# Placing the pieces of the next chunk's front end, and where five decay tiles live, in a selective-scan plus mixture-of-experts kernel

### Which function is being tuned?

```python
x = x + attn(layernorm(x)); x = x + ffn(layernorm(x))

def attn(hs):                                        # D_INNER 512, D_STATE 16
    x, z = split(einsum('bld,ed->bel', hs, in_proj_w))
    x = silu(causal_conv1d(x, conv_w, conv_b))       # depthwise, 4 taps
    for r in (1, 2):
        dt, B, C = split(einsum('bdl,kd->bkl', x, xr_proj_w), [16, 32])
        delta = softplus(dtr_proj_w @ dt + dtr_proj_b)
        h[t] = exp(delta[t] * A) * h[t-1] + delta[t] * x[t] * B[t]
        y_r[t] = sum_n(h[t] * C[t]) + D_r * x[t]
    return ((y_1 - y_2) * silu(z)) @ out_proj_w.T

def ffn(x):                                          # HIDDEN 512, 8 experts, top 2
    t = x * rsqrt(mean(x * x) + eps) * norm_weight
    c = combine(top_k(t @ gate_w.T, 2))
    return x + sum_e c[:, e] * (gelu(t @ W1[e].T + b1[e]) @ W2[e].T + b2[e])
```

### What does the change do?

The decay tiles are numbered 0 to 127 in a chunk. Five of them (23, 27, 28, 31 and 123) go to two new SBUF tiles instead of the three PSUM tiles, and ScalarE makes them earlier: in units 4, 6 and 29 it makes one decay beyond the next unit's first three, in unit 5 two. The units of the next chunk's front end change as well: hn from 10 to 8, the x blocks from 11, 12, 15, 16 to 10, 12, 16, 20, SiLU from 18 to 22, the x projection from 19 to 23 (and the store of its rows, one unit behind it), and two softplus pieces from 15 and 22 to 18 and 19. The number of instructions of each kind stays as it is. `place_loop`, which gives PSUM banks to these pieces, runs on the new numbers, so bank numbers may change too.

```diff
--- before.py
+++ after.py
@@ -40,7 +40,8 @@
 ON_POOL = [un for un in range(UNITS) if un not in ON_DVE]
 NBANK = 4
 DBANKS = 3
-DA_BANK = [i % DBANKS for i in range(TILES - 2)] + [0, 1]
+SPARES = 2
+AHEAD = {4: 1, 5: 2, 6: 1, 29: 1}
 LN_EPS = 1e-5
 RMS_EPS = 1e-6
 N_FRONT, N_WEIGHTS = 3, 15
@@ -57,14 +58,28 @@
 LN2_AT, YBAR_AT, T_AT, LOGITS_AT, TOP_AT, COMB_AT, ACC_AT, CT_AT, B2_AT = 4, 6, 7, 8, 9, 10, 10, 11, 12
 ZSILU_AT = 6
 FFN_AT = 8
-LN_AT, XLN_AT, HN_AT = 0, 3, 10
-X_AT = (11, 12, 15, 16)
+LN_AT, XLN_AT, HN_AT = 0, 3, 8
+X_AT = (10, 12, 16, 20)
 LOAD_AT = 15
-SILU_AT, XP_AT = 18, 19
-DT_AT = {2: (1, 0), 7: (1, 1), 10: (2, 0), 14: (2, 1), 15: (3, 0), 22: (3, 1), 26: (0, 0), 30: (0, 1)}
+SILU_AT, XP_AT = 22, 23
+DT_AT = {2: (1, 0), 7: (1, 1), 10: (2, 0), 14: (2, 1), 18: (3, 0), 19: (3, 1), 26: (0, 0), 30: (0, 1)}
 SCAN0 = NG * UG
 NSUM0 = RING
 CARRIED = FFN_AT // UE
+
+
+def decay_slots():
+
+    spare = {NG * (un + 2) - 1 + n: DBANKS + n for un, ahead in AHEAD.items() for n in range(ahead)}
+    assert (TILES - len(spare)) % DBANKS == 0
+    slots, turn = [], 0
+    for i in range(TILES):
+        slots.append(spare[i] if i in spare else turn % DBANKS)
+        turn += i not in spare
+    return slots
+
+
+DA_SLOT = decay_slots()
 KEPT0 = UNITS
 
 
@@ -234,6 +249,7 @@
         w2_tail = ring[:].rearrange("p a b -> p (a b)")[:, 0:(E + 2) * HB * DM].rearrange("p (e h) -> p e h", e=E + 2)
 
         dA = [ctx.enter_context(nc.psum_tensor(f"dA{i}", [P, T], F32)) for i in range(DBANKS)]
+        dA += [sb(f"dA_spare{i}", [P, T]) for i in range(SPARES)]
         bank = [ctx.enter_context(nc.psum_tensor(f"bank{i}", [P, T], F32)) for i in range(NBANK)]
         ybank = ctx.enter_context(nc.psum_tensor("ybank", [P, T], F32))
 
@@ -716,10 +732,10 @@
                     if jj == 0:
                         rep_ready(act, c, un)
                     before = i - 1
-                    while DA_BANK[before] != DA_BANK[i]:
+                    while DA_SLOT[before % TILES] != DA_SLOT[i] and before > i - DBANKS - 2 * SPARES:
                         before -= 1
                     act.wait_ge(scan_done, SCAN0 + TILES * c + before + 1)
-                    act.activation(dA[DA_BANK[i]][:, :], rep[:, un // UG % 2, jj, 0, :], ACT.Exp,
+                    act.activation(dA[DA_SLOT[i]][:, :], rep[:, un // UG % 2, jj, 0, :], ACT.Exp,
                                    scale=Asc[:, a:a + 1]).then_inc(dA_done, 1)
 
             def first_act(name, g, ph):
@@ -798,9 +814,11 @@
                     ph = loop_phase(c)
                     chain = Chain(act, act_step, pre_steps + c * ACT_STEPS)
                     for un in range(UNITS):
-                        pu, nxt, nun = UNITS * k + un, c + (un + 1) // UNITS, (un + 1) % UNITS
-                        decay(c, NG * un + DBANKS, NG - DBANKS)
-                        decay(nxt, NG * nun, DBANKS)
+                        pu = UNITS * k + un
+                        first = NG * un + DBANKS + AHEAD.get(un - 1, 0)
+                        end = NG * (un + 1) + DBANKS + AHEAD.get(un, 0)
+                        decay(c, first, min(end, TILES) - first)
+                        decay(c + 1, 0, max(end - TILES, 0))
                         keep_last(cc, pu)
                         if un - 1 in DT_AT:
                             q, br = DT_AT[un - 1]
@@ -913,7 +931,7 @@
                     i = NG * un + jj
                     s = states(pu, jj)[:, 0, :]
                     dve.wait_ge(dA_done, TILES * c + i + 1)
-                    dve.tensor_tensor_scan(s, dA[DA_BANK[i]][:, :], s, h[:, k, i:i + 1], ALU.mult,
+                    dve.tensor_tensor_scan(s, dA[DA_SLOT[i]][:, :], s, h[:, k, i:i + 1], ALU.mult,
                                            ALU.add).then_inc(scan_done, 1)
 
             def gated(c, k, q, chain):
```

### What did one profiled run look like?

One profiled execution on the slowest core, in us unless ns is written; L12 is line 12 of the kernel. 1 busy time (PEld: TensorE's weight loads), 2 busy tenths in 40 slices (PEclk: granted clock), 3 DMA queues, 4 the chain that ended last, 5 costly groups with the idle time before them and its releaser, 6 DMA issues.

```text
span 4401.6 us, 54242 instructions
## 1 busy us (share of the span) xinstructions
PE 3777.9 (86%) x13386; PEld 1900.8 (43%) x13386; DVE 3716.9 (84%) x4111; ACT 3082.9 (70%) x4793; POOL 3628.4 (82%) x1676
## 2 busy tenths in 40 slices
PE   5888888888888888888888888888888988888989
PEld 2444444444434434444444444344343444434456
DVE  6798988979889898988989898898988889898851
ACT  4777767677677767777677776777777776777753
POOL 4888888988888888888889888898888888888840
PEclk8899998989899889989889998998989988898999
DMA  5354444535445363453635444453544545354450
GB/s 144 101 131 110 120 116 120 140 101 136 106 107 144 103 153 101 116 130 97 150 105 139 103 111 123 124 139 104 133 108 115 124 113 143 101 128 118 105 174 5
DMA packets 210633, 521.88 MB, mean 119 GB/s; under 512 B 45914, under 2 KB 73186, under 8 KB 210116
## 3 DMA queue, kind: packets, MB, share of 16 engines
q1 hardware_dynamic: 209860, 516.58, 46.2%
q10 hardware_dynamic: 384, 1.05, 0.1%
HBM read 235.26 MB, written 11.67 MB: 56 GB/s over the span
## 4 chain that ended last, share of the span: by engine, by line
PE 45%; DVE 21%; issue 18%; ACT 11%; SPq 2%; DMA 1%; DVEq 1%; POOL 0%; ACTq 0%; POOLq 0%
PE bank L482 13%; PE bank L473 13%; DVE ring L916 11%; PE ybank L455 5%; PE bank L517 3%; PE bank L427 2%; PE bank L419 2%; DVE bank L878 2%; ACT dA L722 2%; DVE ring L899 2%; SPq L1234 2%; DVE acc L944 2%; ACT g L735 1%; PE bank L436 1%; PE bank L465 1%
## 5 line engine op out<-in xcount | busy, mean ns | idle before, releaser
L916 DVE TENSOR_TENSOR_SCAN ring<-dA,h,ring 128x512 f32<-128x512 f32 x2048 | 2485.1, 1265 | 461.3 <-ACT dA L722 437.8
L1126 POOL TENSOR_TENSOR ring<-ring,BC 128x1024 f32<-128x1024 f32 x1024 | 2218.3, 2183 | 518.0 <-DVE ring L916 517.8
L722 ACT ACTIVATE dA<-rep,Asc 128x512 f32<-128x512 f32 x2051 | 1364.5, 686 | 640.1 <-DVE ring L916 595.7
L1114 POOL TENSOR_TENSOR ring<-rep,BC 128x2048 f32<-128x2048 f32 x289 | 1310.2, 4534 | 66.4 <-DMA BC<-bc_rows 49.6
L482 PE MATMUL bank<-w2b,g 128*128 128x256 f32 x4128 | 1111.8, 430 | 161.7 <-ACT g L735 67.2
L473 PE MATMUL bank<-tT,w1b 128*128 128x512 f32 x2064 | 1041.5, 646 | 115.7 <-DVE u L881 57.7
L482 PEld LDWEIGHTS bank<-w2b,g 128*128 128x128 f32 x4128 | 879.2, 218 | 494.2 <-issue 261.4
L473 PEld LDWEIGHTS bank<-tT,w1b 128*128 128x128 f32 x2064 | 392.6, 203 | 745.9 <-issue 612.7
L455 PE MATMUL ybank<-ring,sel 128*32 128x512 f32 x4096 | 612.3, 645 | 101.3 <-DVE zs L925 61.7
L729 ACT ACTIVATE g<-bank,b 128x512 f32<-128x512 f32 x532 | 353.9, 683 | 383.6 <-PE bank L473 382.3
L899 DVE TENSOR_TENSOR ring<-rep,bank 128x2048 f32<-128x2048 f32 x225 | 509.0, 2262 | 10.6 <-DMA rep<-dd 10.6
(11 more groups left out here) (124 smaller groups left out, 2461.0 us busy)
## 6 DMA issues: line engine op xcount, KB each, us to landing
rep<-dd SPq DMA_DIRECT2D x2056, 128.0 KB, 2.3
BC<-bc_rows SPq DMA_DIRECT2D x268, 256.0 KB, 7.4
w1b<-in_w SPq DMA_DIRECT2D x129, 512.0 KB, 4.1
w2b<-in_w SPq DMA_DIRECT2D x129, 512.0 KB, 3.5
xln<-in_x SPq DMA_DIRECT2D x18, 512.0 KB, 5.9
out<-acc SPq DMA_DIRECT2D x18, 512.0 KB, 5.7
x<-in_x SPq DMA_DIRECT2D x17, 512.0 KB, 6.7
ring<-in_w SPq DMA_DIRECT2D x10, 512.0 KB, 10.7
```

What stands on the lines that cost most here:

```text
L722: act.activation(dA[DA_BANK[i]][:, :], rep[:, un // UG % 2, jj, 0, :], ACT.Exp, scale=Asc[:, a:a + 1]).then_inc(dA_done, 1)
L916: dve.tensor_tensor_scan(s, dA[DA_BANK[i]][:, :], s, h[:, k, i:i + 1], ALU.mult, ALU.add).then_inc(scan_done, 1)
L1114: pool.tensor_tensor(states(pu, 0, N4), rep[:, un // UG % 2, :, 1, :], row, ALU.mult).then_inc(b_pool, 1)
L1126: pool.tensor_tensor(products(pu, 2 * half, 2), states(pu, 2 * half, 2), row, ALU.mult).then_inc(hc_done, 1)
```

### How long did it take before?

| | |
|---|---|
| time, median of 3 runs | 4405.99 us (4399.65 to 4410.66) |
| profiled execution, its own time | 4403.42 us |
| its span in the profile | 4401.6 us |
| TensorE (PE) busy | 3777.9 us, 86% |
| VectorE (DVE) busy | 3716.9 us, 84% |
| GpSimd (POOL) busy | 3628.4 us, 82% |
| ScalarE (ACT) busy | 3082.9 us, 70% |
| mean granted TensorE clock | 0.905 of full speed |

### Faster or slower?

Run time stayed within half a per cent, up by 0.27%.

| | before | after |
|---|---|---|
| median | 4405.99 us | 4418.32 us (4411.58 to 4424.17) |
| ratio to before | | 1.0027 (95% interval 1.0015 to 1.0039) |
| span of the profiled execution | 4401.6 us | 4409.9 us |
| DVE busy | 3716.9 us | 3763.3 us |
| POOL busy | 3628.4 us | 3662.4 us |

A forecast was written before the change was run, and what follows sets the result against it. VectorE's scans set the pace and run dry at ScalarE's GELU or SiLU with table loads. Per chunk -4.5 - 0.5 - 1.5 + 2 + 0.5 = -4 us, times 16 is -64 us: 4342 us, range 4280 to 4402.

The forecast's parts named there:

- Four to five of the 7.4 us of waits in units 5 to 7 go, and half a microsecond by the tile of unit 29: Units 5 to 7 and 29: decays made ahead let VectorE scan while ScalarE is away; 4.5 and 0.5 us less a chunk.
- a scan at 1.19 us: Units 5 to 7: two decays made ahead give VectorE two more scans, 2 x 1.19 us, while ScalarE is away.
- ScalarE's piece in unit 5 waits for TensorE: Unit 5: TensorE, on the chain with 3.65 us for one expert piece, takes back 0.5 us of the gain a chunk.
- The new places cost 2 us and gain 1.5 us in a chunk: Units 11 to 17: fewer pieces in a row, 1.5 us less; unit 22: SiLU behind unit 21's GELU, 2 us more.
- SiLU right behind the GELU of unit 21 makes scans wait: Unit 22: SiLU comes where scans already wait 2.72 us; counted as 2 us more a chunk.
- the strongest way that the prediction saw to a slower kernel: SiLU behind GELU stalls scans by 7.4 us, TensorE waits hold gains to 4 us; about 4460 us, slower 0.12.

### Why was the prediction wrong, and where it held?

**The main cause.** The prediction was 4342 us, 4280 to 4402 us, and faster; the kernel took 4418.32 us, 0.27% slower. The change is two changes of opposite sign. The spare tiles with their earlier decays alone took 4378.58 us against 4401.41 us, 0.48% faster. The new places alone took 4490.03 us, 2.0% slower, with scans waiting 513.4 us for decays against 437.8. Put on top of the spare tiles the places cost 1.0027 / 0.9952 = 1.0075, about 33 us, and that outweighs the 23 us which the tiles bring.

**"Four to five of the 7.4 us of waits in units 5 to 7 go, and half a microsecond by the tile of unit 29": the mechanism held.** With the tiles alone, waits of scans for decays fell from 437.8 to 305.1 us, 8.3 us a chunk, and units 5 to 7 have none. The prediction was too low here, and the effect still brought less time than it said (23 us, 1.4 us a chunk, in place of 5), for the next two reasons.

**Missing from the sum: a scan that reads its decay from SBUF is held up by GpSimd.** The prediction took a scan at 1.19 us wherever its decay lay (its own rows give (3.63 - 1.28) / 2 = 1.18 us, which changes nothing). With the tiles alone, the 80 scans from SBUF took 2095 ns each, 80 x (2.095 - 1.265) = 66 us on VectorE, 4.2 us a chunk, about what the prediction had counted as gain. The same five decays in SBUF but made no earlier made the kernel 73 us slower by the medians, 51 us in its fastest execution, so the location costs, by itself, at least twice the net gain. In the profile of the full change the hold-up is seen one by one: the 16 scans that begin with no GpSimd product under way take 1.26 us, and each of the 64 that begin inside one ends 1.07 to 1.13 us after that product and takes up to 3.11 us, and products that start behind such a scan take 3.14 instead of 2.18 us. The kernel before already showed it, in a 64-element operation that took 2.23 us while GpSimd was busy and took 0.79 us in a chunk of the kernel after. The Trainium skill, page "SBUF — State Buffer", section "Who interferes with whom", says that a VectorE instruction with two SBUF inputs contends with a GpSimd instruction that reads SBUF, that the ports the two share are an exclusive lock, and that issue order decides who blocks. The traces here agree, with those numbers, in both directions. A scan has its running product in SBUF already; moving the decay from PSUM to SBUF makes it such an instruction; the 1968 scans with the decay in PSUM stayed at 1.265 us in the same execution.

**"ScalarE's piece in unit 5 waits for TensorE", counted as 0.5 us: a term too small.** With the spare tiles alone it is VectorE that waits longer for TensorE, 48.9 us more than before, 3.1 us a chunk, of which 2.5 us come in units 5 and 7, where it no longer waits for decays.

**"The new places cost 2 us and gain 1.5 us in a chunk": the step that failed, in size and in the mechanism.** The prediction looked only at how ScalarE's long pieces stand next to each other. Measured, the places cost 89 us by themselves, 5.5 us a chunk. In units 11 to 17, where it put the gain of 1.5 us, scans did wait less for decays, 8.5 us a chunk against 9.7 (means of 14 chunks, places alone against before); but in units 9 and 10, for which it counted nothing, they waited 6.9 us against 2.5. Two things that it left out are seen at TensorE. Moving only hn to unit 8 and the first x block to unit 10 cost 49 us: hn comes between two expert pieces, and the banks are given out anew, so that in unit 13 TensorE waits 3.96 us for a bank that a bias add frees, where it waited 2.76 us for one that a convolution frees; the GELU comes later and scans wait 6.05 us at unit 14 instead of 4.51. The other is that a softplus piece moved to unit 19 holds its bank until ScalarE's copy in unit 20. TensorE waits for it in unit 21, and its granted clock falls. Of the kernel after, TensorE in unit 21 (idle before, in brackets):

```profile
2333.18 1.12 PE L481 MATMUL bank<-dbl,bsel 32*128 32x512 f32 x2 [2.18 <-ACT dd L718]
2334.23 1.81 PE L471 MATMUL ybank<-ring,sel 128*32 128x512 f32 x8
2335.97 4.60 PE L489 MATMUL bank<-tT,w1b 128*128 128x512 f32 x8
```

In the kernel before the same eight products in that unit took 3.70 us at full clock:

```profile
2332.45 3.70 PE L473 MATMUL bank<-tT,w1b 128*128 128x512 f32 x8
```

The stretches in which VectorE runs the scans of units 21 and 22 (us, busy us of PE, PEld, DVE, ACT, POOL, then the granted clock), before and after; TensorE is at other pieces in part of them, 60 products before and 44 after:

```profile
2329.00:2345.80 16.80, 15.19 (x60) 6.59 (x59) 13.80 (x11) 14.39 (x22) 15.07 (x7) 1.00 0.50 131
```

```profile
2331.70:2349.90 18.20, 14.59 (x44) 6.82 (x44) 16.14 (x14) 16.25 (x25) 12.56 (x6) 0.81 0.46 125
```

The clock was 1.00 (2.4 GHz all through) before and 0.81 after, so part of the stretch ran at 1.2 GHz, after TensorE had been idle for 2.18 us, and again after 2.13 us. With the two softplus pieces back in units 15 and 22, all other new places kept, the kernel took 4437.61 us instead of about 4490: the bank wait shrank from 43.9 to 18.2 us over the span, and some 54 us went. That these 54 us are the bank wait's is not shown, since the pieces moved on ScalarE and VectorE as well: with the x blocks of units 16 and 20, SiLU, the x projection and the same two softplus pieces moved but hn and the first x block left, the wait was 40.1 us and the kernel only 3 us slower, because the 4.9 us a chunk that its scans lost in units 20 and 21 came behind 3.9 us gained in units 16 to 19.

**"SiLU right behind the GELU of unit 21 makes scans wait": it did not.** At unit 22 scans waited 2.93 us on average before and 1.93 us after; with a new wait of 1.03 us in unit 21 the two units come to the same. The timeline suggests that the convolution of the x block that came to unit 21 gave VectorE work while ScalarE was away; no run took it alone. With the two softplus pieces back in units 15 and 22 and SiLU still in unit 22, scans did not wait at unit 22 at all. This was also the strongest way that the prediction saw to a slower kernel, with about 4460 us; the kernel did get slower, but by another way.

**What stays open.** The costs don't add up: the early group alone (hn and the first x block) cost 49 us, the late group alone (all other new places) 3 us (ratio 1.0008), both together 89 us. Counted from the start of a chunk, both together are 2.4 us later than the two delays added up; of these 0.7 us come ahead of unit 5, 0.7 us in units 16 and 17, and 0.9 us in unit 22. What makes them was not isolated. Nor was it settled why the spare tiles bring more with the new places (4490 to 4418 us) than with the old (4401 to 4379 us): by unit 8 the scans are 2.4 us ahead in both, and behind it 0.7 us of that are lost with the old places and 2.7 us more are won with the new. It is open, too, why four executions of the kernel with the five tiles in SBUF, made no earlier, took some 20 us more than the fifth, and whether the two softplus pieces are what costs in the full kernel, where they were not put back alone. hn alone is not the early group's cost in the full kernel: with hn back in unit 10 it took 4422.19 us, and the wait moved from units 9 and 10 to unit 11.

### What carries over to other kernels?

A buffer that takes a wait off the engine that sets the pace is worth the wait less what the buffer's location costs: before moving an operand from PSUM to SBUF, count the SBUF inputs of the instruction that reads it and look at what GpSimd does at that moment; here longer scans took about half of the waits saved (67 of 133 us). When pieces are moved in a woven schedule, follow for each the bank that it takes and the one that waits for it next, since a new order of banks can put a wait on TensorE far from the piece that moved. And split a change that has two parts before judging it: here one part was worth keeping.

### What did the runs show of the hardware?

- A VectorE scan with its decay and its second operand in SBUF and a GpSimd product of SBUF data exclude each other: scans of 1.26 us took up to 3.11 us, and 64 of 64 that began inside a product ended 1.07 to 1.13 us after it; products of 2.18 us took 3.14 us behind a scan, and those of 4.53 us took 5.46 us behind a longer one.
- Idle stretches of TensorE of 2.18 us and 2.73 us came before a fall of the granted clock to half where it had been full: eight products of 128x512 took 4.60 us and 5.26 us in place of 3.70 us.
